# Attention block on one core: PSUM score slots that change their part from round to round

### Which function is being tuned?

```python
h = layernorm(x) * (1 + ca) + sa              # x: 1 x 4096 x 256, modulation from c
q = einsum('bnhd,hed->bnhe', heads(h), Wq)    # 16 heads of 16; q is query, key and value
scores = einsum('bnhe,bmhe->bhnm', q, q) / NORM
attn = softmax(scores, axis=-1)               # 16 heads x 4096 x 4096 exponentials
y = einsum('bhnm,bmhe->bnhe', attn, q).reshape(B, N, D) @ Wp.T + bp
x = x + ga * y
x = x + gb * ffn(layernorm(x) * (1 + cb) + sb)  # norm, 256 -> 1024, silu, 1024 -> 256
```

### What was edited?

The slot that VectorE copies alternates between slot 2 (even rounds) and slot 0 (odd rounds), and the wide exp takes the other two, which lie side by side. Of the next round's first two pairs, the one that goes to the slot copied in the round before is scored first; it waits for the copy only. The other one, and the third pair, wait for the wide exp. Before, the first two pairs of a round both waited for the wide exp, and the third for the copy. The waits for keys and queries are taken ahead of the scores of a round.

```diff
+def copied_slot(at):
+    return (S_RING - 1) * (1 - at % 2)
+
+def score_slot(n):
+    at, i = divmod(n, S_RING)
+    away = copied_slot(at)
+    return away if i == S_RING - 1 else [s for s in range(S_RING) if s != away][i]
+
+def scoring_order(at):
+    pairs = list(range(S_RING * at, min(S_RING * at + S_RING, GROUPS * PAIRS)))
+    if at > 0 and score_slot(pairs[0]) != copied_slot(at - 1):
+        pairs[0], pairs[1] = pairs[1], pairs[0]
+    return pairs
+
+def scored(count):
+    at, over = divmod(count, S_RING)
+    return count + 1 if over == 1 and scoring_order(at)[0] != S_RING * at else count
...
+        def from_psum(at):
+            first = 2 * (at % 2)
+            return ps_scores[:, first:first + 4, :]
...
-                    sp.wait_ge(scores_ready, K_PAIRS * (part + 1))
+                    sp.wait_ge(scores_ready, scored(K_PAIRS * (part + 1)))
...
-                    act.activation(place(n, 2), ps_scores[:, 0:4, :], ACT.Exp, scale=scale).then_inc(exps_done, 1)
+                    act.activation(place(n, 2), from_psum(at), ACT.Exp, scale=scale).then_inc(exps_done, 1)
...
-                    if n >= S_RING:
-                        pe.wait_ge(copied, n // S_RING) if i == 2 else pe.wait_ge(exps_done, exps_with(n - S_RING))
+                    if at > 0:
+                        pe.wait_ge(copied, at) if slot == copied_slot(at - 1) else pe.wait_ge(exps_done, exps_with(S_RING * (at - 1)))
...
-                        last = pe.matmul(ps_scores[:, 2 * i + b, :], keys[rows, part % K_RING, hq, col:col + P],
+                        last = pe.matmul(ps_scores[:, 2 * slot + b, :], keys[rows, part % K_RING, hq, col:col + P],
...
-                        for n in range(S_RING * at, min(S_RING * at + S_RING, GROUPS * PAIRS)):
+                        for n in sorted(scoring_order(at)):
+                            operands_in(n)
+                        for n in scoring_order(at):
                             scores(n)
...
-                pe.wait_ge(copied, ROUNDS - 1)
+                pe.wait_ge(exps_done, exps_with(S_RING * (ROUNDS - 2)))
...
-                    dve.tensor_copy(place(n), ps_scores[:, 4:6, :]).then_inc(copied, 1)
+                    dve.tensor_copy(place(n), ps_scores[:, 2 * score_slot(n):2 * score_slot(n) + 2, :]).then_inc(copied, 1)
```

More of the change, by code:

```diff
@@ L819, in _, with operands_in @@
                 pe.wait_ge(shift0_in, 16 * 4)
-                def scores(n):
+                def operands_in(n):
                     gg, p = divmod(n, PAIRS)
-                    i = n % S_RING
                     c, group = divmod(gg, Q_GROUPS)
-                    j, hq = divmod(p, Q_HEADS)
                     part = n // K_PAIRS
@@ L830, in scores @@
                         pe.wait_ge(q_in[group], FILL_Q + (FILL_Q + FILL_SHIFT) * c)
-                    if n >= S_RING:
-                        pe.wait_ge(copied, n // S_RING) if i == 2 else pe.wait_ge(exps_done, exps_with(n - S_RING))
+                def scores(n):
+                    gg, p = divmod(n, PAIRS)
+                    at, slot = n // S_RING, score_slot(n)
+                    c, group = divmod(gg, Q_GROUPS)
+                    j, hq = divmod(p, Q_HEADS)
+                    part = n // K_PAIRS
+                    if at > 0:
+                        pe.wait_ge(copied, at) if slot == copied_slot(at - 1) else pe.wait_ge(exps_done, exps_with(S_RING * (at - 1)))
                     for b in range(2):
                         rows, col = slice(64 * b, 64 * b + 64), (j % K_STEPS) * P
-                        last = pe.matmul(ps_scores[:, 2 * i + b, :], keys[rows, part % K_RING, hq, col:col + P],
+                        last = pe.matmul(ps_scores[:, 2 * slot + b, :], keys[rows, part % K_RING, hq, col:col + P],
                                          asks[rows, group * Q_HEADS + hq, :], start=True, stop=True)
```

### What does the profiler show before the change?

The page is one execution under the profiler, slowest core; times in us unless marked ns, Lnnn a source line. Parts: engine busy times, 40 slices in busy tenths (PEclk is TensorE's granted clock), DMA queues, the critical chain, the costliest instruction groups (busy, mean ns, idle before and its releaser), DMA issues.

```text
span 2023.6 us, 43276 instructions
## 1 busy us (share of the span) xinstructions
PE 1897.8 (94%) x18477; PEld 550.9 (27%) x18477; DVE 1193.2 (59%) x1632; ACT 1938.3 (96%) x1491; POOL 1.3 (0%) x6
## 2 busy tenths in 40 slices
PE   6888889999999999999999999999999999999998
PEld 5411112222222222222222222222222222222225
DVE  7446455765576555755557555765557555575545
ACT  3899999999999999999999999999999999999992
POOL 0000000000000000000000000000000000000000
PEclk9999999999999999999999999999999999999999
DMA  5541111121212212111111211111121111111100
GB/s 164 144 136 43 40 51 42 48 56 42 52 42 52 52 44 60 46 43 46 52 52 46 58 42 50 44 52 53 43 62 44 40 51 55 49 35 38 42 12 12
DMA packets 121346, 108.14 MB, mean 53 GB/s; under 512 B 21936, under 2 KB 120112, under 8 KB 120896
## 3 DMA queue, kind: packets, MB, share of 16 engines
q1 hardware_dynamic: 120400, 103.69, 19.2%
q10 hardware_dynamic: 752, 1.67, 0.2%
HBM read 96.49 MB, written 8.65 MB: 52 GB/s over the span
## 4 chain that ended last, share of the span: by engine, by line
ACT 78%; issue 11%; PE 6%; DVE 1%; DVEq 0%
ACT attend_probs L799 42%; ACT attend_probs L804 34%; PE attend_sums L846 2%; ACT attend_half_tanh L793 1%; PE attend_scores L835 1%; PE attend_out L854 1%; PE attend_scores L854 1%; DVE attend_probs L1020 0%; DVE attend_st L1038 0%; DVE attend_x L1014 0%; ACT attend_ffn_in L810 0%; PE attend_scores L860 0%; DVE attend_st L1219 0%; DVE z L1230 0%; DVE attend_rs L155 0%
## 5 line engine op out<-in xcount | busy, mean ns | idle before, releaser
L799 ACT ACTIVATE attend_probs<-attend_scores 128x2048 f32<-128x2048 f32 x683 | 1322.1, 1936 | 3.4 <-PE attend_scores L835 3.2
L1020 DVE COPY attend_probs<-attend_scores 128x1024 f32<-128x1024 f32 x682 | 835.1, 1225 | 701.4 <-PE attend_scores L835 692.8
L846 PE MATMUL attend_sums<-attend_probs,values 128*17 128x512 f32 x8192 | 1006.8, 597 | 0.3
L804 ACT ACTIVATE attend_probs<-attend_probs 128x1024 f32<-128x1024 f32 x682 | 762.6, 1118 | 1.2 <-DVE attend_probs L1020 1.2
L835 PE MATMUL attend_scores<-asks,keys 64*128 64x512 f16 x4096 | 562.0, 380 | 99.9 <-ACT attend_probs L799 73.6
L835 PEld LDWEIGHTS attend_scores<-asks,keys 64*128 64x128 f16 x4096 | 149.6, 94 | 711.7 <-ACT attend_probs L799 588.2
L846 PEld LDWEIGHTS attend_sums<-attend_probs,values 128*17 128x17 f32 x8192 | 174.0, 96 | 510.3 <-issue 459.1
L854 PE MATMUL attend_out<-w,hidden 128*32 128x256 f32 x1920 | 124.2, 379 | 0.0
L854 PE MATMUL attend_out<-attend_ffn_in,w 128*32 128x512 f32 x896 | 116.6, 592 | 0.0
L854 PEld LDWEIGHTS attend_out<-w,hidden 128*32 128x32 f32 x1920 | 62.0, 110 | 86.4 <-issue 64.3
L1109 DVE TENSOR_SCALAR attend_half_in<-attend_out,b_col 128x512 f32<-128x512 f32 x56 | 42.1, 751 | 16.3 <-PE attend_out L854 14.8
(11 more groups left out here) (146 smaller groups left out, 538.2 us busy)
## 6 DMA issues: line engine op xcount, KB each, us to landing
keys<-parts_dram SPq DMA_DIRECT2D x768, 64.0 KB
keys<-parts_dram SPq DMA_DIRECT2D x256, 56.0 KB
asks<-parts_dram SPq DMA_DIRECT2D x192, 64.0 KB
start_x_in<-L_attn_x SPq DMA_DIRECT2D x8, 512.0 KB, 9.6
parts_dram<-start_q_parts SPq DMA_DIRECT2D x16, 256.0 KB, 2.6
attend_x_now<-L_attn_x SPq DMA_DIRECT2D x8, 512.0 KB, 4.3
out<-base SPq DMA_DIRECT2D x16, 256.0 KB, 2.6
asks<-parts_dram SPq DMA_DIRECT2D x64, 56.0 KB
```

The lines of the kernel that those rows point to most:

```text
L799: act.activation(place(n, 2), ps_scores[:, 0:4, :], ACT.Exp, scale=scale).then_inc(exps_done, 1)
L804: act.activation(place(n + 2), place(n + 2), ACT.Exp, scale=scale).then_inc(exps_done, 1)
L846: last = pe.matmul(ps_sums[32 * hq:32 * hq + E1, :], values[:, j + STEPS * b, (gg % Q_GROUPS) * Q_HEADS + hq, :], place(gg * PAIRS + Q_HEA ...
L1020: dve.tensor_copy(place(n), ps_scores[:, 4:6, :]).then_inc(copied, 1)
```

### What were the times without the change?

| What | Value |
|---|---|
| Time, median of 3 executions | 2024.87 us (2024.51 to 2025.68) |
| Profiled execution, span | 2023.6 us |
| TensorE matmul busy | 1897.8 us (94%) |
| ScalarE busy | 1938.3 us (96%) |
| VectorE busy | 1193.2 us (59%) |
| Wide exp, L799 | 683 of 1936 ns |
| Narrow exp, L804 | 682 of 1118 ns, 1.2 us idle before them |
| Tanh, L793 | 56 of 653 ns |
| Copy of scores, L1020 | 682 of 1225 ns |
| Score matmuls, L835 | 4096, first at 80.3 us, last at 1966.3 us |

### What was predicted before the run?

The prediction took ScalarE to bound the attention stage. It summed 5.6 us from 56 tanh rounds and say 2 us from elsewhere to 7.6 us gained, and forecast 2017.5 us, range 2012.0 to 2022.5.

### Did it help?

The edit hardly moved the run time (-0.19%).

The changed kernel took 2021.52 us (median of 14, 2019.77 to 2024.40) against 2025.12 us for the kernel before in the same comparison: a ratio of 0.9981, 95% interval 0.9974 to 0.9989, so about 3.6 us faster. The profiled execution has a span of 2019.9 us, 3.7 us less than before.

The account below looks back on a forecast made before the run.

Parts of the forecast that it names:

- Ordinary rounds have nothing to give: Attention stage, ordinary rounds: ScalarE's own pace sets the 0.95 us from narrow to wide exp, so no gain there.
- 56 tanh rounds at 0.10 us, 5.6 us: Attention rounds with a tanh: ScalarE waits 0.10 us for scores in each of 56, so 5.6 us is gained.
- Some 13 us lost in all, of which 2 us more come back at group borders and first tanh rounds: Attention stage: about 13 us lost beyond 1873 us of rounds and tanhs; the early pair returns say 2 us more.
- VectorE's copy keeps its place: Attention stage, VectorE: its copy, its waits and the tail were to stay where they are; no gain counted.
- Early writes could slow the wide exp: TensorE's writes during the wide exp's PSUM reading: 0.02 us in each of 683, 13.7 us added, about 2031 us; slower 0.06.

### Why was the prediction right on the side and half off in size?

**The main cause.** One pair of scores is now made while the wide exp runs, so TensorE is a little ahead where it is the late engine. With that order alone undone, and the alternating slots kept, the kernel took 2025.54 us, as before the change (ratio 1.0000, 0.9991 to 1.0009), against 2021.52 us with it. In the profiled executions the attention stage gained 4.89 us: 1.72 in rounds with a tanh, 1.89 in its first three rounds, 1.01 in six rounds whose copy comes late and 0.27 in all others; the stage ahead of it, which the change leaves alone, ended 1.46 us later. The forecast was 2017.5 us, range 2012.0 to 2022.5: the time fell inside it, but near its slow end, since the gain was 3.6 us and not 7.4. That it fell inside is in part luck: some 2.9 of the 4.89 us came from rounds for which the sum had only a guess of 2 us.

**Ordinary rounds have nothing to give: right.** The 617 rounds that no tanh, late copy or start touches take 2.712 us from wide end to wide end before and 2.711 us after, though TensorE's first scores start 0.28 us before the wide exp ends instead of after it. ScalarE is the limit there: in most rounds the next wide exp starts 0.94 to 0.95 us after a 1024-element exp, and the next instruction 1.75 to 1.78 us after a 2048-element one, in both traces. The Trainium skill, page "ScalarE: Activation LUTs", section "What ACT_TABLE_LOAD costs", puts an activation with immediate operands at 186 ns plus 0.833 ns per element, with 93 ns of overlap between neighbours. With the scale, which these exps take from a register, counted as an immediate, that makes 946 ns for 1024 elements and 1.80 us for 2048, an estimate by that page of the Trainium skill; the trace agrees on the first, and on the second, which is longer than the measured 1.75 to 1.78 us, the trace decides.

**56 tanh rounds at 0.10 us, 5.6 us: this step failed.** It took one late round as typical of all 56 and supposed that a pair of head start removes each delay. In the trace before, only 33 of 56 are late (3.34 us for 3.23): those in which TensorE has two units of values and a piece of other work. Of these, 14 became punctual: 184.50 to 182.78 us, 1.72 us gained instead of 5.6. The head start is one pair and is not rebuilt. Where rounds with and without a tanh alternate, TensorE has 6.05 us of work per two rounds and ScalarE 5.94 us; in such a section TensorE is the limit, the lead is spent at its head, and from then on the first pair waits behind TensorE's own queue. At the head of one such section all scores of a round are made 0.67 us behind the wide exp's end (863.20 + 0.94 against 861.39 + 2.08), and 0.88 us before the change (864.96 + 0.82 against 862.90 + 2.00), by modelled ends. This lead of 0.21 us, spent at 6.05 - 5.94 = 0.11 us per two rounds, should last for two rounds with a tanh, an estimate; the 14 that became punctual are indeed the first two in each of the seven sections, one per query block from the second on. Taking about 0.2 us off TensorE per two rounds, by leaving 64 of 512 columns out of one product (two pieces of 0.94 us for 1.04), removed all 19 remaining late rounds (2019.64 us), and in the kernel before 31 of 33 (2021.82 us). The trace before the change could have told this: in a late round the score loads came at 874.45 us, 0.80 us after the wide exp had ended (871.78 + 1.87 = 873.65), right behind a feed-forward piece of TensorE (873.48 + 1.04 = 874.52, by modelled ends), and that piece, not the wide exp, held them:

```profile
871.78 1.87 ACT L799 ACTIVATE attend_probs<-attend_scores 128x2048 f32<-128x2048 f32 x1
873.48 1.04 PE L854 MATMUL attend_out<-attend_ffn_in,w 128*32 128x512 f32 x8
874.45 0.33 PEld L835 LDWEIGHTS attend_scores<-asks,keys 64*128 64x128 f16 x6 [0.84 <-issue]
```

**Some 13 us lost in all, of which 2 us more come back at group borders and first tanh rounds: the loss was too large, the part about right by luck.** The loss was worked out from starts 2.70 us apart, though the ends are 2.71 us apart. By ends, 626 rounds at 2.711 and 56 at 3.228 us are 1877.9 us of the 1885.9 us between the first and the last wide end, so 8.1 us were lost. What came back beside the tanh rounds is 1.89 us in the first three rounds and 1.01 us in six rounds with a late copy. Group borders had nothing to give: none of the 617 other rounds is longer than 2.76 us in either trace.

**VectorE's copy keeps its place: wrong in six rounds.** Six rounds have a copy that comes late behind VectorE's batch norm, and their narrow exp waits for it: it starts 2.00 to 2.01 us after the wide one in three of them and 2.28 to 2.29 us in the other three, where ordinary rounds have 1.75 to 1.78; after the change it is 1.90 to 1.96 and 2.16 to 2.18 us. One of these narrow exps, first before and then after:

```profile
1062.52 1.06 ACT L804 ACTIVATE attend_probs<-attend_probs 128x1024 f32<-128x1024 f32 x1 [0.40 <-DVE attend_probs L1020]
```

```profile
1060.52 1.06 ACT L835 ACTIVATE attend_probs<-attend_probs 128x1024 f32<-128x1024 f32 x1 [0.19 <-DVE attend_probs L1058]
```

VectorE's norm waits for TensorE's projection. By modelled ends, that ends 0.01 us behind the wide exp before (1059.42 against 1059.41) and 0.20 us ahead of it after (1057.42 against 1057.62), so the copy comes earlier too, and the wait falls from 0.40 to 0.19 us. The six rounds gave 1.01 us.

**Early writes could slow the wide exp: not seen.** Its recorded mean rose from 1936 to 2015 ns, but the ends stayed 2.71 us apart. A price of 0.02 us per wide exp is not to be seen; the longer records are earlier starts.

### What carries over to other kernels?

Before counting on a head start for an engine, add up its work over the whole section in which it is late: one buffer of lead is spent once, and where the work per period is above the other engine's, only less work in that section helps. Count the late periods one by one instead of taking one for all. Compare the pace of an engine by ends and not by durations or starts once its inputs come early.

### What did the runs show of the hardware?

- An activation's recorded duration contains its wait behind the one before. With scores ready early the wide exp grew from 1.88 to as much as 2.22 us in the record while ends stayed 2.71 us apart; at 1493 us a narrow exp (1492.07 + 1.39) ends 0.45 us after the next wide one has started (1493.01).
- With the first pair of each round waiting for the copy and for the wide exp the kernel took 2029.28 us; with one wait on each pair, and no pair early either, 2025.54 us. With two waits the score loads began 0.11 us after the wide exp's end (1061.67 to 1061.78) where the kernel before took 0.05 us (1059.41 to 1059.46), and late rounds took 3.42 us, against 3.35 us with one wait and no pair early. These two kernels also score the pairs in another order, so it is not shown that the second wait alone costs this.
- In the first two rounds TensorE has no other work than scores; in the third it also multiplies exps with the values. Windows of TensorE at the head of the attention stage (length, busy, granted clock, DMA share, GB/s), first before, then after:

```profile
82.00:84.00 2.00, 1.17 (x6) 0.76 0.23 52
84.00:86.00 2.00, 0.46 (x4) 0.50 0.24 54
86.00:88.00 2.00, 2.00 (x14) 0.50 0.44 113
```

```profile
82.00:84.00 2.00, 0.68 (x8) 1.00 0.20 48
84.00:86.00 2.00, 0.85 (x6) 1.00 0.25 55
86.00:88.00 2.00, 1.39 (x14) 1.00 0.21 50
```

Before, the granted clock falls to 0.50 (the 1.2 GHz level) after TensorE had waited 1.75 us for the wide exp; after, where TensorE's wait, which the copy ends, is 1.32 us, it stays at 1.00 (2.4 GHz), and the three rounds take 8.13 instead of 10.02 us. What the lower clock costs is seen in the third round, timeline before, then after:

```profile
87.06 3.27 PE L846 MATMUL attend_sums<-attend_probs,values 128*17 128x512 f32 x16
90.92 1.88 ACT L799 ACTIVATE attend_probs<-attend_scores 128x2048 f32<-128x2048 f32 x1 [1.35 <-PE attend_scores L835]
```

```profile
87.54 1.91 PE L882 MATMUL attend_sums<-attend_probs,values 128*17 128x512 f32 x16
```

The same 16 matmuls take 3.27 us for 1.91, and ScalarE then stands idle for 1.35 us, most of the 1.89 us that these rounds gained. The clock fell in all four traces of kernels without an early pair (the kernel before, with and without the lighter product, and the changed kernel with its first pair held by two waits or with the order undone) and stayed in the two with one (the changed kernel, with and without the lighter product). But those two had a fall to 0.83 and 0.85 at 30 to 40 us, in a stage that the change doesn't touch, and the first wide exp starts anywhere from 80.8 to 82.4 us. Whether the early pair keeps the clock up stays open, and so does how much of the 3.6 us it makes.
